# Loading and splitting the weights ahead of the last chunk of x, and loading the residual rows behind more adjacency tiles, in a graph layer

## What was changed

The load of w_f moves from SyncE's DMA queue, where it stood ahead of the fourth chunk of x, to the head of ScalarE's queue. On VectorE the peak of the weights is taken right after the first peak of x, and both w_lo parts are made before the peak of the fourth chunk; the second scale of x and r_first follow after that. SyncE issues the residual rows when 2 * NG = 8 adjacency loads have landed, where it was NG = 4.

```diff
--- before.py
+++ after.py
@@ -252,13 +252,11 @@
             sp.dma_start(acols[:], a_cols).then_inc(v_loaded, 16)
             sp.dma_start(w6[:, :, 0:4], w_small).then_inc(v_loaded, 16)
             for c in range(NB):
-                if c == NB - 1:
-                    sp.dma_start(w_f[:], w_rhs).then_inc(w_loaded, 16)
                 sp.dma_start(x_t[:, :, c * IB:(c + 1) * IB], xT[:, :, c * IB:(c + 1) * IB]).then_inc(x_loaded[c], 16)
             sp.dma_start(zbias[:], gate_bias.partition_broadcast(P)).then_inc(misc_loaded, 16)
             sp.dma_start(bg[:], b_row.partition_broadcast(P)).then_inc(misc_loaded, 16)
             sp.dma_start(halfpow[:], expo.partition_broadcast(P)).then_inc(misc_loaded, 16)
-            sp.wait_ge(adj_ready, NG)
+            sp.wait_ge(adj_ready, 2 * NG)
             sp.dma_start(x_r[:], xrows).then_inc(rows_loaded, 16)
             with sp.Fori(0, NB - 1) as b:
                 sp.wait_ge(res_out, b * IT + IT)
@@ -345,6 +343,7 @@
                                      scale=chunk_scale(c)).then_inc(xh_done, 1)
 
 
+            act.dma_start(w_f[:], w_rhs).then_inc(w_loaded, 16)
             act.wait_ge(v_done, 1)
             nc.scalar.copy(w6[:, :, 4:6], gcn[0][:, 0:2 * KT].rearrange("p (k c) -> p k c", k=KT))\
               .then_inc(v_copied, 1)
@@ -530,34 +529,32 @@
             peak_of_x(0)
             dve.wait_ge(peak_parts, 1)
             nc.vector.tensor_scalar(peak_x[:, 0:1], peaks_x[:, 0:1], TINY, None, ALU.max).then_inc(peak_x_done, 1)
+            dve.wait_ge(w_loaded, 16)
+            link(nc.vector.tensor_reduce(peaks_w[:, 0:1], w_f[:], AX.XY, ALU.max, apply_absolute_value=True))
             dve.wait_ge(v_copied, 1)
-            nc.vector.tensor_reduce(peaks_w[:, 1:2], w6[:], AX.XY, ALU.max, apply_absolute_value=True)
+            link(nc.vector.tensor_reduce(peaks_w[:, 1:2], w6[:], AX.XY, ALU.max, apply_absolute_value=True))
+            nc.vector.tensor_tensor(peak_w[:, 0:1], peaks_w[:, 0:1], peaks_w[:, 1:2], ALU.max)
+            nc.vector.tensor_scalar(peak_w[:, 1:2], peaks_w[:, 1:2], TINY, None, ALU.max).then_inc(peak_w_done, 1)
             peak_of_x(1)
             scale_of_x(0)
             peak_of_x(2)
-            dve.wait_ge(w_loaded, 16)
-            link(nc.vector.tensor_reduce(peaks_w[:, 0:1], w_f[:], AX.XY, ALU.max, apply_absolute_value=True))
-
-            nc.vector.tensor_tensor(peak_w[:, 0:1], peaks_w[:, 0:1], peaks_w[:, 1:2], ALU.max)
-            nc.vector.tensor_scalar(peak_w[:, 1:2], peaks_w[:, 1:2], TINY, None, ALU.max).then_inc(peak_w_done, 1)
-            peak_of_x(3)
-            dve.wait_ge(peak_parts, NB)
-            link(nc.vector.tensor_reduce(peaks_x[:, 0:1], peaks_x[:], AX.X, ALU.max))
-            nc.vector.tensor_scalar(peak_x[:, 1:2], peaks_x[:, 0:1], TINY, None, ALU.max).then_inc(peak_x_done, 1)
             dve.wait_ge(top_w_done, 1)
             link(nc.vector.tensor_scalar(top_w[:, 0:1], top_w[:, 0:1], TINY, None, ALU.max))
             link(nc.vector.reciprocal(inv_w[:], top_w[:]))
             nc.vector.tensor_scalar(scale_w[:], inv_w[:], XTOP, None, ALU.mult).then_inc(scale_w_set, 1)
             x_low(0)
-            scale_of_x(1)
-            nc.vector.tensor_scalar(r_first[:], top_x[:, 0:1], inv_x[:, 1:2], RDOWN, ALU.mult,
-                                    ALU.mult).then_inc(r_first_set, 1)
             for k in range(KT):
                 dve.wait_ge(wh_done, k + 1)
                 nc.vector.scalar_tensor_tensor(out=w_lo[:, k, :], in0=w_f[:, k, :], scalar=scale_w[:, 0:1],
                                                in1=w_hi[:, k, :], op0=ALU.mult,
                                                op1=ALU.subtract).then_inc(w_split, 1)
-
+            peak_of_x(3)
+            dve.wait_ge(peak_parts, NB)
+            link(nc.vector.tensor_reduce(peaks_x[:, 0:1], peaks_x[:], AX.X, ALU.max))
+            nc.vector.tensor_scalar(peak_x[:, 1:2], peaks_x[:, 0:1], TINY, None, ALU.max).then_inc(peak_x_done, 1)
+            scale_of_x(1)
+            nc.vector.tensor_scalar(r_first[:], top_x[:, 0:1], inv_x[:, 1:2], RDOWN, ALU.mult,
+                                    ALU.mult).then_inc(r_first_set, 1)
             dve.wait_ge(scale_w_set, 1)
             link(nc.vector.tensor_scalar(w6_hi, w6[:], scale_w[:, 1:2], None, ALU.mult))
             nc.vector.scalar_tensor_tensor(out=w6_lo, in0=w6[:], scalar=scale_w[:, 1:2], in1=w6_hi,
```

## What the kernel has to compute

```
# x: 2048 x 256, adj: 2048 x 2048 of 0 and 1
h = x @ W_sa
scores = (h @ a_left)[:, None] + (h @ a_right)[None, :]
e = where(adj != 0, exp(-leaky_relu(scores, 0.01)), 0)
x_a = (e / (sum(e, axis=1) + 1e-5)) @ h
x_b = adj @ (x @ W_gcnb) + b_gcnb
gate_a = sigmoid(concat([adj @ x, x]) @ Wa.T + ba)
gate_b = sigmoid(concat([adj @ x, x]) @ Wb.T + bb)
out = layernorm(x + sigmoid(gate_a * x_a + gate_b * x_b))
```

## Baseline

| | before |
|---|---|
| time, median of 3 | 192.22 us |
| span of the profiled execution | 189.5 us |
| TensorE matmul busy | 174.4 us (92%) |
| VectorE busy | 154.7 us (82%) |
| ScalarE busy | 122.1 us (64%) |
| chain that ended last: TensorE | 66% |
| chain that ended last: DMA | 18% |

### Profiler output for the unedited kernel

The page is one execution under the profiler, slowest core; times in us unless marked ns, Lnnn a source line. Parts: engine busy times, 40 slices in busy tenths (PEclk is TensorE's granted clock), DMA queues, the critical chain, the costliest instruction groups (busy, mean ns, idle before and its releaser), DMA issues.

```text
span 189.5 us, 4092 instructions
## 1 busy us (share of the span) xinstructions
PE 174.4 (92%) x1464; PEld 140.8 (74%) x1464; DVE 154.7 (82%) x315; ACT 122.1 (64%) x209; POOL 17.8 (9%) x31
## 2 busy tenths in 40 slices
PE   1695999999899999999999999999999999999960
PEld 1441464468678888888888888888888888888850
DVE  0389999989288995499999939999996699987783
ACT  2135937942799881969459756981983879377231
POOL 0004014211221000000030000003000000030121
PEclk9999999999999999999999999999999999999995
DMA  4972908999999960000002000000020000002011
GB/s 117 237 284 33 189 3 161 214 344 301 214 214 213 216 129 0 0 0 0 0 2 111 0 0 0 0 0 0 24 86 0 3 2 0 3 0 111 3 55 57
DMA packets 5692, 15.76 MB, mean 83 GB/s; under 512 B 1200, under 2 KB 1840, under 8 KB 5552
## 3 DMA queue, kind: packets, MB, share of 16 engines
q0 software_dynamic: 2304, 8.39, 22.5%
q1 hardware_dynamic: 3376, 7.22, 11.0%
HBM read 21.90 MB, written 2.10 MB: 127 GB/s over the span
## 4 chain that ended last, share of the span: by engine, by line
PE 66%; DMA 18%; issue 5%; DVE 5%; ACT 2%; SPq 2%; POOL 1%; POOLq 0%
PE gcn L849 13%; PE gcn L851 13%; PE att L865 13%; PE att L859 13%; PE att L861 13%; DMA x_r<-in_xrows 7%; DMA adj<-in_adjT 6%; DMA w_f<-in_w 4%; SPq L257 1%; DVE f_lo L493 1%; DVE peaks_w L539 1%; ACT f L321 1%; DVE peaks_x L521 1%; ACT x_r L387 1%; DVE x_t L651 1%
## 5 line engine op out<-in xcount | busy, mean ns | idle before, releaser
L859 PE MATMUL att<-r_hi,f_hi 128*128 128x257 f16 x256 | 61.8, 273 | 0.9 <-ACT f_hi L328 0.9
L861 PE MATMUL att<-r_lo,f_hi 128*128 128x256 f16 x256 | 61.7, 272 | 0.0
L849 PE MATMUL gcn<-r_hi,adj 128*128 128x258 f16 x256 | 60.7, 273 | 0.0
L851 PE MATMUL gcn<-r_lo,adj 128*128 128x258 f16 x256 | 60.5, 272 | 0.0
L321 ACT ACTIVATE f<-f,expo_f 128x512 f32<-128x512 f32 x64 | 43.4, 717 | 24.0 <-DVE f L484 23.9
L484 DVE SCALAR_TENSOR_TENSOR f<-sl_wide,s,miss 128x512 f32<-128x512 f32 (+1 forms) x64 | 45.1, 746 | 0.9
L865 PE MATMUL att<-r_hi,f_lo 128*128 128x257 f16 x256 | 45.4, 273 | 0.2 <-DVE f_lo L493 0.2
L493 DVE TENSOR_TENSOR f_lo<-f,f_hi 128x1024 f16<-128x1024 f32 x32 | 38.9, 1219 | 5.5 <-ACT f_hi L328 5.2
L328 ACT CAST f_hi<-f 128x1024 f16<-128x1024 f32 x32 | 32.9, 1030 | 0.0
L859 PEld LDWEIGHTS att<-r_hi,f_hi 128*128 128x128 f16 x256 | 24.9, 97 | 4.4 <-ACT f_hi L328 1.2
L865 PEld LDWEIGHTS att<-r_hi,f_lo 128*128 128x128 f16 x256 | 24.8, 97 | 3.7 <-DVE f_lo L493 0.5
(11 more groups left out here) (106 smaller groups left out, 157.4 us busy)
## 6 DMA issues: line engine op xcount, KB each, us to landing
adj<-in_adjT POOLq DMA_DIRECT2D x16, 512.0 KB, 9.3
x_t<-in_xT SPq DMA_DIRECT2D x4, 512.0 KB, 7.5
x_r<-in_xrows SPq DMA_DIRECT2D x1, 2048.0 KB, 13.0
out_dram<-x_r SPq DMA_DIRECT2D x3, 512.0 KB, 2.6
w_f<-in_w SPq DMA_DIRECT2D x1, 512.0 KB, 8.5
out_dram<-x_r SPq DMA_DIRECT2D x4, 128.0 KB, 1.8
wsat<-in_w_saT SPq DMA_DIRECT2D x1, 256.0 KB, 2.6
bg<-in_b_row SPq DMA_DIRECT2D x1, 128.0 KB, 6.9
```

The source lines that it names most:

```text
L849: nc.tensor.matmul(gcn[it][:, 0:GC], a, r_hi[:, jt, G0:RC], start=(jt == 0), stop=False, skip_group_check=True)
L851: return nc.tensor.matmul(gcn[it][:, 0:GC], a, r_lo[:, jt, G0:RC], start=False, stop=(jt == JT - 1), skip_group_check=True)
L859: nc.tensor.matmul(att[it][:, 0:HC], f, r_hi[:, jt, 0:HC], start=(jt == 0), stop=False, skip_group_check=True)
L861: nc.tensor.matmul(att[it][:, 0:D], f, r_lo[:, jt, 0:D], start=False, stop=False, skip_group_check=True)
```

## Forecast, written ahead of the run

TensorE, all but saturated from 18.6 us, was taken to set the end, with the residual rows deciding its idle time. Sum: 192.2 + 10.3 (late rows) + 1.5 (start) + 1.5 (slow matmuls) = 205.5 us, range 202.0 to 208.5.

## Timing with the edit

The kernel now needs 6.1% more time.

| | before | after |
|---|---|---|
| time, median | 191.7 us (4 runs) | 203.44 us (4 runs) |
| ratio to before | | 1.0614 [1.0559, 1.0669] |
| span of the profiled execution | 189.5 us | 201.3 us |
| TensorE matmul busy | 174.4 us | 177.2 us |

The kernel is 6.1% slower. A fourth run of the kernel before, of 191.07 us, brought its median down to 191.7 us. Ratios leave disturbed executions out while medians take all of them, so for the third kernel of the experiments, where two of four executions were disturbed, the two do not match exactly.

What follows compares the result with a forecast made beforehand.

Steps and rivals of the forecast that it cites:

- Rows 10.3 us later, and all of it through to TensorE: Residual rows land at 58.7 us; no TensorE work is left to cover that, so 10.3 us come through whole.
- The transfer as long as before, 12.97 us: Residual rows' transfer: eight adjacency tiles remain, so the rows share the engines as before, taking 13.0 us.
- 1.5 us for slow matmuls after the idle time: TensorE on resumption: after about 10 us idle, matmuls run slowly at first, estimated at 1.5 us.
- 1.5 us lost at the start: VectorE at the start: later second scale of x delays the small products and adjacency loads 2 and 3; 1.5 us.
- The first product perhaps 1 us earlier: TensorE at the start: the first product waits for w_lo, so it would begin perhaps 1 us earlier.
- the base: Time of the kernel before, to which the forecast added its terms: 192.2 us.

Runs made afterwards that it cites:

- the third kernel of the experiments: The changed kernel with ScalarE's wait for the residual rows and its adds put behind pairs 4 to 7 instead of 2 to 5; 194.79 us, ratio 1.0121.

## Review

### Why the prediction was right in the main, and where a step missed

The forecast was 205.5 us, range 202.0 to 208.5; measured were 203.44 us. **The main cause is the later start of the residual rows: with the threshold of eight adjacency tiles as the only edit, the kernel before became 5.9% slower (ratio 1.0588 [1.0497, 1.0679]), where the whole change made it 6.1% slower (1.0614 [1.0559, 1.0669]).** With the threshold put back to four and the new order of the start kept, the ratio was 1.0037 [0.9996, 1.0079].

- *Rows 10.3 us later, and all of it through to TensorE.* The mechanism was right. The rows landed at 58.63 instead of 48.33 us, and TensorE came back at 61.92 instead of 51.62 us. The reason is order, not bandwidth: ScalarE waits for the rows before the add to them, and the casts of f_hi for the following units stand behind it. With that add and its wait moved behind two more pairs of units, the rows landed no earlier (issued at 48.61 us, 12.07 us under way), but TensorE waited 1.4 us instead of 9.7, and the ratio fell to 1.0121 [1.0012, 1.0231]. The Trainium skill, page "PSUM — Partial Sum Buffer", section "Engine vs sequencer instructions", says that ScalarE's queue is a strict FIFO; the trace agrees, as ScalarE stood 11.8 us at the add while the next cast behind it had had its input since 46.85 us.
- *That both figures are 10.3 us is luck.* The forecast took four more adjacency tiles of 2.46 us each, 9.84 us, and 0.5 us by a misreading: it counted on from GpSimd's issue at 35.86 us but took off the start of the rows at 35.36 us. The 2.46 us held (issues at 37.16, 39.62, 42.09 and 44.53 us), though both issues that it was read from, at 35.86 and 38.32 us, came after the rows' start. Measured, the rows' issue moved by 11.14 us, 9.84 us for the tiles and 1.3 us from the later start, and the transfer gave 0.84 us back.
- *The transfer as long as before, 12.97 us.* This is the term that was mis-sized: it took 12.13 us, and 11.90 us with the late rows alone.
- *1.5 us for slow matmuls after the idle time.* Right. The 20 matmuls from the resumption to 66.00 us took 4.08 us, and the next 20 took 2.20 us, at a granted clock of 0.50 and then 0.99: 1.2 and 2.4 GHz. Before the change the same 20 took 2.59 us with a short wait among them, so the difference between the kernels is 1.5 us. The Trainium skill, page "TensorE: Matmul & The Clock Gate", section "HAM oscillation — how this bites in real kernels", says that a wait for a transfer can bring the array back to the low rate, which then comes on top of the wait; the trace agrees.
- *1.5 us lost at the start.* The mechanism was right: VectorE set the second scale of x at 19.51 instead of 17.52 us, and the fourth adjacency tile landed 1.3 us later, which moved the rows by as much. The times cannot tell this term from nothing or from 1.5 us. By itself the new start cost 0.37%, at most 0.79% or 1.5 us; the whole change and the late rows alone differ by 0.3 points, give or take 1.1. By itself part of it is also hidden: with only the load of the weights moved, the first unit began 0.96 us later than before (41.87 instead of 40.91 us), but the 1.1 us that TensorE had waited near 52 us were gone, and the time did not change.
- *The first product perhaps 1 us earlier.* This step missed: it began at 18.67 us, against 18.60 before. The wait for w_lo was gone, but the weights now shared the engines with the first chunk of x, which landed at 8.80 instead of 7.37 us. TensorE's sl products (the node vectors times the left score vector), which come before, began 1.44 us later and took 9.75 instead of 8.99 us. With the new start alone they took 8.59 us and the first product did begin 1.2 us earlier, at 17.38 us; but TensorE then stood 2.1 us at ScalarE's third sl_wide copy, which empties the bank for the third row tile and waits behind the second scale of x. The Trainium skill, page "DMA: Bandwidth & Descriptors", section "Issuing engines are not separate DMA queues", says that transfers from different issuing engines interleave on the same 16 DMA engines; that agrees with w_f moved alone to ScalarE's queue, where the first chunk landed at 9.45 us and the time did not change (ratio 0.9999 [0.9961, 1.0037]).

Added up with the measured terms, the span grew by 9.84 us (four more tiles), 1.3 us (start) and 1.5 us (slow matmuls), less 0.84 us (shorter transfer): 11.8 us, the whole of it. The forecast had 13.3 us, 1.5 us more: 0.5 us from the misreading, 0.84 us from the transfer and 0.2 us from the start. The other 0.5 us of its distance is the base, 192.22 us where the median is now 191.7 us. How the small cost of the start divides between the later chunk and VectorE's new order stays open: it is under what these runs tell apart.

### What to carry to other kernels

Before a load is put behind others, look for the first instruction that waits for it and for what stands behind that instruction on the same engine. Here four units of prepared work covered the rows but for 1.1 us while they landed at 48.33 us, and not at 58.63 us. If a load must be late, its consumer must go late as well: two places in ScalarE's order were worth about 5% here. Before a step is moved forward, look at what moves behind it: the wait of 2.1 us for w_lo went, but the second scale of x came 2 us later, and a wait of 1.0 us for the copy behind it took its place.

### What the runs showed of the hardware

TensorE's granted clock fell after a short wait in one case and not in another of the same length. With the new start alone, f16 products of 512 columns ran from 17.38 us at a granted clock of 1.00; a wait of 2.09 us that ended at 22.22 us was followed by a stretch of 4.3 us at 0.60, with 12 matmuls. The kernel with the adds moved has the same start, and after a wait of 2.15 us its stretch was at 0.60 too. The kernel before waited 2.13 us up to 18.60 us, behind f32 products, and went on at 1.00. What makes the difference wasn't tried.

While the rows were under way the DMA engines moved more than beside adjacency loads alone, though their busy share was about the same (the changed kernel; window, length, TensorE busy us and matmuls, granted clock, share of the DMA engines, GB/s):

```profile
39.60:46.50 6.90, 6.90 (x52) 1.00 1.07 215
46.50:58.60 12.10, 5.72 (x53) 0.87 1.04 300
```

An estimate from these rows: 85 GB/s more over 12.1 us is 1.0 MB, half of the 2 MB of the rows. The other half came out of the adjacency loads, whose issues at 49.49, 54.57 and 60.07 us are 5.1 and 5.5 us apart instead of 2.46 us. TensorE has no wait for an adjacency load in its trace, so this slowing did not reach it.
